# Row batches fetched on two DMA queues: moved to later halves, with the last ones taken between steps

### Which function is being tuned?

```python
# N = 12500 nodes, E = 200000 edges sorted by dst, D = 128, T = 5 edge types
def _round(x, w, b, gamma, beta, src, dst, etype):
    h = relu(_bn(x, gamma, beta))
    h3 = (einsum('nd,od->no', h, w) + b).reshape(N, T, D)
    msg = h3[src, etype]
    return segment_sum(msg, dst, num_segments=N)
h_new = _round(_round(x, w1, b1, ...), w2, b2, ...)         # rounds 0 and 1
x = _layernorm(x + h_new + x)
...
h = x @ W_in                                                # continuous-filter convolution
W_ij = (ssp(f_ij @ Wf1 + bf1) @ Wf2 + bf2) * cutoff
out = segment_sum(h[src] * W_ij, dst)
x = _layernorm(x + ssp(out @ Wo1 + bo1) @ Wo2 + bo2)
```

### What was edited?

The ten groups that aren't gathered by POOL move from halves 60 to 166 to halves 112 to 186. Their number stays ten. The batches that were put over the raw tiles of halves 0 to 3 are put over those of halves 2, 3, 5 and 6, and wait for those to be summed. ACT issues 4 units after each raw tile from tile 32 on (before: 2 from tile 18, 5 from tile 32), then 40 units in one piece after the last raw tile, then 3 after each chunk of nodes. SP issues 80 units of batch 4 at first and 3 beside each chunk. From raw tile 32 on the transform of a raw tile (`raw_made`) is done one half after its transposition (`raw_tile`).

```diff
+import itertools
...
@@ -84,11 +86,12 @@
 RAW_TWICE = 2 * 16
 TURNED = CHUNKS
 RAW_BEFORE = (0, RAW_ITERS[0] * ITER_TILES)
-FETCHED = ((60, 0), (62, 0), (92, 0), (94, 0), (112, 0), (114, 0), (144, 0), (146, 0), (164, 0), (166, 0))
+FETCHED = ((112, 0), (114, 0), (132, 0), (134, 0), (148, 0), (150, 0), (176, 0), (178, 0), (184, 0), (186, 0))
 BATCHES = len(FETCHED) // 2
 SP_BATCHES, ACT_BATCHES = (0, 2, 4), (1, 3)
-ACT_FIRST_RAW = 18
-ACT_UNITS = (2, 5)
+FETCH_HALF = (None, 2, 3, 5, 6)
+ACT_FIRST_RAW, ACT_UNITS = RAW_TWICE, 4
+LATE_FIRST, LATE_UNITS = {4: 80, 3: 104}, 3
 ROW_BYTES = 4 * D
 FIRST_STEPS = BESIDE * STEP_SLOTS
 STEPS = FIRST_STEPS + STEPS_IN[1]
@@ -100,7 +103,7 @@
 CONSTANTS = 18
 assert 0 < LAST_TILES <= GROUP_TILES
 assert ITERS % 2 == 0 and FIRST_ITERS % 2 == 0 and CHUNK_ITERS % 2 == 0
-assert all(2 * n + 2 * n * ITER_TILES - RAW_TWICE + 4 <= 2 * CHUNK_ITERS for n in RAW_ITERS)
+assert all(2 * n + 2 * n * ITER_TILES - RAW_TWICE + 5 <= 2 * CHUNK_ITERS for n in RAW_ITERS)
 assert all(k // GATHER_SLOTS < PAIRS - 1 for k, j in FETCHED)
 assert X_COLS * X_PARTS == N and X_COLS % BN_CHUNK == 0 and GROUPS % 4 == 0
 assert FIRST_STEPS >= STEPS_IN[0] and FIRST_STEPS <= WIDE and HOT <= WIDE and 4 * LOOP4Y == OUT_SLOTS * LOOP8Y == CHUNKS - 1
@@ -205,7 +208,7 @@
             spare[:, at:at + half_cols], spare[:, at + half_cols:at + 2 * half_cols])]
             for spare, at in ((buf_x, RAW_ITERS[0] * ITER_TILES * P), (buf_a, RAW_ITERS[1] * ITER_TILES * P or 3 * WIDE))]
         raw_rows = [c[:, 0:RAW_TILES * P].rearrange("p (t n) -> p t n", n=P) for c in (buf_x, buf_a)]
-        fetched = [[first_batch[:, :]] + [c[:, b * COLS_HALF:(b + 1) * COLS_HALF] for b in range(BATCHES - 1)] for c in (buf_x, buf_a)]
+        fetched = [[first_batch[:, :]] + [c[:, b * COLS_HALF:(b + 1) * COLS_HALF] for b in FETCH_HALF[1:]] for c in (buf_x, buf_a)]
         row_stages = [buf_a[:, i * WIDE:(i + 1) * WIDE] for i in range(6, CHUNKS)] + [
             x_onehot[:, 2, :], x_onehot[:, 3, :], work[:, 8 * WIDE:9 * WIDE], work[:, 9 * WIDE:10 * WIDE],
             edge_rows[:, 3 * WIDE + P:4 * WIDE + P], onehot[:, :, :, :].rearrange("p h t n -> p (h t n)")[:, COLS:COLS + 2 * P]]
@@ -381,7 +384,11 @@
         FETCH_INC = COLS_HALF * 16
 
         def raw_summed(p, i):
-            return RAW_BEFORE[p] // HALF_TILES + (i - 1) + 2
+            return RAW_BEFORE[p] // HALF_TILES + FETCH_HALF[i] + 2
+
+        def late_units(i, m):
+            first = LATE_FIRST[i] if m else 0
+            return range(first + (m - 1) * LATE_UNITS if m else 0, min(P, LATE_FIRST[i] + m * LATE_UNITS))
 
         def fetch_rows(engine, kind, p, i, e):
             rows = table[p].rearrange("(o n) d -> o (n d)", o=1).bitcast(u8)
@@ -399,8 +406,12 @@
                 n = RAW_TWICE + (n - RAW_TWICE) // 2 if n % 2 == 0 else -1
             return n if 0 <= n < RAW_ITERS[p] * ITER_TILES else None
 
+        def raw_made(p, k):
+            t, before = raw_tile(p, k), raw_tile(p, k - 1)
+            return t if t is not None and t < RAW_TWICE else before if before is not None and before >= RAW_TWICE else None
+
         def raw_half(p, k):
-            t = raw_tile(p, k)
+            t = raw_made(p, k)
             return t // HALF_TILES if t is not None and t % HALF_TILES == HALF_TILES - 1 else None
 
         def turns(engine, first, end, rolled=False):
@@ -447,8 +458,12 @@
                         sp.wait_ge(s_raw_agg, raw_summed(p, i))
                     if p:
                         sp.wait_ge(s_acc[0], SUMS + 2 * (FETCHED[2 * i + 1][0] - 2 * RAW_ITERS[0] + 1))
-                    for e in range(P):
+                    for e in late_units(i, 0) if i in LATE_FIRST else range(P):
                         fetch_rows(nc.sync, mybir.EngineType.SP, p, i, e)
+
+            def fetch_late(p, m):
+                for e in late_units(SP_BATCHES[-1], m):
+                    fetch_rows(nc.sync, mybir.EngineType.SP, p, SP_BATCHES[-1], e)
 
             for rnd in range(2):
                 def store_messages(n, q):
@@ -471,6 +486,7 @@
                     fetch_batches(0)
                     for m in range(CHUNKS):
                         store_nodes(TURNED + m, m, y_row_stage)
+                        fetch_late(0, m + 1)
 
             def load_attributes(h, half):
                 sp.dma_start(f_sb[:, h, :], dram["attr"][ds(half * (2 * RBF), 2 * RBF), :]).then_inc(s_f_in[h], 16)
@@ -500,9 +516,10 @@
             store_chunk(0)
             for h in range(2):
                 load_ends(h, h)
-            with sp.Fori(1, CHUNKS_IN - 1) as m:
+            for m in range(1, CHUNKS_IN - 1):
                 sp.wait_ge(s_y, m + 1)
                 load_x(m + 1)
+                fetch_late(1, m)
                 store_chunk(m)
             sp.wait_ge(s_y, CHUNKS_IN)
             load_x(CHUNKS_IN)
@@ -733,6 +750,12 @@
                 nc.scalar.activation(row_stages[m % len(row_stages)][:, 0:blocks * P], ps_node_rows[m % 2][:, 0:blocks * P],
                                      ACT.Copy).then_inc(s_node_staged, 1)
 
+            def fetch_some(rnd, units):
+                for i, e in itertools.islice(sources, units):
+                    if e == 0:
+                        act.wait_ge(s_raw_agg, raw_summed(rnd, i))
+                    fetch_rows(nc.scalar, mybir.EngineType.Activation, rnd, i, e)
+
             for rnd in range(2):
                 feat = buf_x if rnd == 0 else buf_a
 
@@ -755,7 +778,7 @@
                 act.wait_ge(s_setup, FETCH_LINKS)
                 for q in range(SLOTS):
                     act.wait_ge(s_row_out[q], rows_out(rnd, q))
-                sources, taken = [(i, e) for i in ACT_BATCHES for e in range(P)], 0
+                sources = iter([(i, e) for i in ACT_BATCHES for e in range(P)])
                 for t in range(RAW_ITERS[rnd] * ITER_TILES):
                     n = RAW_BEFORE[rnd] + t
                     act.wait_ge(s_raw_turned, n + 1)
@@ -763,12 +786,9 @@
                         act.wait_ge(s_raw_mm, n - 1)
                     nc.scalar.activation(h_stage[:, t % 2, :], ps_raw_turned, ACT.Relu,
                                          bias=bn_shift[:, 0:1], scale=bn_scale[:, 0:1]).then_inc(s_raw_h, 1)
-                    units = ACT_UNITS[t >= RAW_TWICE] if t >= ACT_FIRST_RAW else 0
-                    for i, e in sources[taken:taken + units]:
-                        if e == 0:
-                            act.wait_ge(s_raw_agg, raw_summed(rnd, i))
-                        fetch_rows(nc.scalar, mybir.EngineType.Activation, rnd, i, e)
-                    taken += units
+                    if t >= ACT_FIRST_RAW:
+                        fetch_some(rnd, ACT_UNITS)
+                fetch_some(rnd, P + LATE_FIRST[ACT_BATCHES[-1]] - (RAW_TILES - ACT_FIRST_RAW) * ACT_UNITS)
 
                 for m in range(CHUNKS * (1 - rnd)):
                     cols = min(4, BLOCKS - 4 * m) * P
@@ -777,6 +797,7 @@
                     if n:
                         act.wait_ge(s_node_out, 16 * n)
                     nc.scalar.activation(y_row_stage[:, 0:cols], ps_node_rows[n % 2][:, 0:cols], ACT.Copy).then_inc(s_node_staged, 1)
+                    fetch_some(0, LATE_UNITS)
 
 
             def sum_squares(m, squared):
@@ -803,6 +824,7 @@
 
             for m in turns(act, 0, CHUNKS_IN):
                 deviation(m)
+                fetch_some(1, LATE_UNITS)
 
             def softplus_magnitudes(k):
 
@@ -1289,7 +1311,7 @@
 
             def round_half(p, acc, r, u, h, i, bases, beyond):
                 k = r * 2 + h
-                t = None if beyond else raw_tile(p, k - 1)
+                t = None if beyond else raw_made(p, k - 1)
                 if beyond:
                     ranked = ()
                     build_onehot(p, k + 1, 1 - h)
@@ -1757,7 +1779,7 @@
 
             def aggregate(p, r2, u, h, beyond, between=None, passed=None):
                 r = r2 * 2 + u
-                raw = None if beyond else raw_tile(p, r * 2 + h)
+                raw, made = (None, None) if beyond else (raw_tile(p, r * 2 + h), raw_made(p, r * 2 + h))
                 closing = isinstance(r2, int) and r2 == PAIRS - 1 and 2 * u + h == GATHER_SLOTS - 1
                 slot = 2 * u + h
                 rows_in_slot = gathered[p][slot]
@@ -1792,7 +1814,8 @@
                 else:
                     if raw is not None:
                         turn_raw(p, raw)
-                        transform_raw(p, raw)
+                    if made is not None:
+                        transform_raw(p, made)
                     if raw_half(p, r * 2 + h - 2) is not None:
                         sum_raw(p, raw_half(p, r * 2 + h - 2))
 
```

### What did one profiled run look like?

How to read it: one execution, slowest core, us unless ns; L and a number is a source line. 1 busy time by engine, 2 the same in 40 slices (tenths; PEclk the granted TensorE clock), 3 DMA queues, 4 the chain that set the end, 5 groups by cost and what they waited for, 6 DMA issues and landing times. The chain is left out here.

```text
span 6380.0 us, 90383 instructions
## 1 busy us (share of the span) xinstructions
PE 4196.6 (66%) x18221; PEld 2923.2 (46%) x18221; DVE 3922.3 (61%) x7540; ACT 1636.9 (26%) x3905; POOL 4521.8 (71%) x4709
## 2 busy tenths in 40 slices
PE   8565555554446665555555556777777789999798
PEld 4344443443434444443444444333333346666596
DVE  6665544443335888777766766444334458778698
ACT  4000000000002100000000002666566666666404
POOL 5777777777777777777777776777777777777604
PEclk9656556655557666655555767888888889999899
DMA  9222222222224422222222333333333357777696
GB/s 348 58 55 55 56 55 56 55 55 58 67 66 171 137 55 55 56 55 56 55 55 65 97 91 93 102 102 104 102 104 105 106 172 232 231 233 231 196 315 206
DMA packets 450891, 728.00 MB, mean 114 GB/s; under 512 B 113774, under 2 KB 225967, under 8 KB 449617
## 3 DMA queue, kind: packets, MB, share of 16 engines
q1 hardware_dynamic: 294130, 403.93, 20.4%
q0 software_dynamic: 148032, 316.34, 17.0%
q10 hardware_dynamic: 8192, 2.11, 0.1%
HBM read 509.18 MB, written 212.75 MB: 113 GB/s over the span
## 5 line engine op out<-in xcount | busy, mean ns | idle before, releaser
L640 POOL DMA_INDIRECT edge_rows<-messages,idx_stage x1432 | 1366.4, 954 | 436.8 <-issue 436.2
L1787 PE MATMUL banks<-onehot,edge_rows 128*128 128x128 f32 x2864 | 661.1, 405 | 730.4 <-DMA edge_rows<-messages,idx_stage 730.0
L701 POOL DMA_INDIRECT sorted_rows<-edge_rows,idx_stage x784 | 757.8, 967 | 296.4 <-issue 218.4
L701 POOL DMA_INDIRECT sorted_rows<-buf_a,idx_stage x784 | 757.7, 966 | 284.0 <-issue 233.6
L1787 PEld LDWEIGHTS banks<-onehot,edge_rows 128*128 128x128 f32 x2864 | 578.6, 300 | 816.7 <-DMA edge_rows<-messages,idx_stage 815.5
L640 POOL DMA_INDIRECT buf_a<-messages,idx_stage x727 | 693.2, 954 | 228.0 <-issue 221.2
L640 POOL DMA_INDIRECT buf_x<-messages,idx_stage x727 | 696.5, 958 | 222.3 <-issue 221.2
L764 ACT ACTIVATE h_stage<-banks,bn_shift,bn_scale 128x128 f32<-128x128 f32 x160 | 73.2, 457 | 2453.9 <-PE banks L1720 1989.8
L1919 PE MATMUL banks<-work,buf_a 128*128 128x128 f32 x4744 | 590.2, 278 | 70.8 <-DVE work L1493 36.7
L1535 DVE SCALAR_TENSOR_TENSOR buf_a<-banks,bf,buf_a 128x512 f32<-128x512 f32 x392 | 294.2, 751 | 549.8 <-PE banks L1956 536.1
L1919 PEld LDWEIGHTS banks<-work,buf_a 128*128 128x128 f32 x4744 | 563.4, 193 | 130.2 <-issue 122.3
(11 more groups left out here) (219 smaller groups left out, 7498.2 us busy)
## 6 DMA issues: line engine op xcount, KB each, us to landing
buf_a<-sorted_rows SPq DMA_DIRECT2D x593, 288.0 KB, 3.7
messages<-work SPq DMA_DIRECT2D x196, 320.0 KB, 3.6
buf_a<-dst_rows SPq DMA_DIRECT2D x198, 256.0 KB
first_batch<-messages SPq DMA_DIRECT2D x2048, 0.5 KB
buf_x<-messages ACTq DMA_DIRECT2D x2048, 0.5 KB
buf_x<-messages SPq DMA_DIRECT2D x2048, 0.5 KB
buf_a<-messages ACTq DMA_DIRECT2D x2048, 0.5 KB
buf_a<-messages SPq DMA_DIRECT2D x2048, 0.5 KB
```

The source lines that it names most:

```text
L640: nc.gpsimd.indirect_dma_start(gathered[p][h][:, t, :], None, source, bass.IndirectOffsetOnAxis(ap=idx_stage[:, h, t:t + 1], axis=0),).the ...
L701: nc.gpsimd.indirect_dma_start(sorted_rows, bass.IndirectOffsetOnAxis(ap=idx_stage[:, 2 * u + h, t:t + 1], axis=0), msg_halves[2 * u + h][ ...
L1787: last = nc.tensor.matmul(ps_sums[p][slot][j], rows_in_group[:, t, :], hot[:, j * GROUP_TILES + t, :], start=(t == 0), stop=(t == tiles - 1))
```

### How long did it take before?

| | before |
|---|---|
| median of 3 runs | 6384.24 us (6373.43 to 6389.16) |
| profiled execution, its own time | 6382.05 us |
| its span | 6380.0 us |
| granted TensorE clock, mean of the span | 0.724 |
| PE busy | 4196.6 us (66%) |
| DVE busy | 3922.3 us (61%) |
| ACT busy | 1636.9 us (26%) |
| POOL busy | 4521.8 us (71%) |

### What was predicted before the run?

POOL's gathers bound both rounds and their sums stay, so the gain is about nothing; a possible new POOL wait adds 0 to 10 us to 6384, giving 6387 us, 8 times in 10 between 6370 and 6410.

### What happened to the run time?

New time over old: 1.0014, so close to no change.

The kernel after takes 6392.69 us (median of 32 runs, 6375.89 to 6405.31), beside 6383.8 us for the kernel before (median of 32 runs, 6371.05 to 6402.55). The ratio is 1.0014, with a 95% interval of 1.0007 to 1.0020: about 9 us slower. Single executions of either kernel spread over some 30 us, so the two profiled ones, 12 us apart, show where time went and not how much on average.

A forecast was written before the change was run, and what follows sets the result against it.

The forecast's parts named there:

- the gathers of GpSimd (POOL) bound both rounds: In both rounds, 1443 gathers at 0.952 us plus 0.30 us of issue make 1807 us, unchanged, so about no gain.
- never: Before the change, POOL is never held up by DVE, PE or a buffer; its only other wait is 6.5 us.
- PE's wait on ACT between transposing and transforming raw tiles: In the rounds, the change removes these waits, but on engines with slack: DVE busy 139 of 200 us, PE 106.
- this chain: Round 1: ACT issues 44 units after the last raw tile, DVE waits for the first deviation, POOL lives on its slots.
- hides just about, or costs up to 10 us once: Round 1: POOL's reserve just about covers DVE's wait on ACT, or POOL loses up to 10 us once.
- ACT's piece: After the last raw tile ACT issues 4 and then 40 units, 44 x 3.6 = 159 us, from half 136 on.
- DVE's wait: Round 1: DVE wants the first deviation at half 150, some 20 to 25 us before ACT is free.
- POOL's reserve: Round 1: four slots give POOL about 30 us, less the 5 us of a skipped group.
- two banks of node rows: Round 0: two banks of node rows hide the same burst of ACT's issuing.
- The late units: 3 units in 11 us fit into an iteration's 20 us; batch 4 is complete some 2 halves before half 184.
- its way to 6415 us: Strongest opposite case: DVE's stall, the backlog and a late last batch hold POOL 30 us or more; slower by over 0.3%: 0.17.

### Why was the prediction right on the time, and where its sum was off?

**What bounds the rounds.** The prediction held that the gathers of GpSimd (POOL) bound both rounds, and that their number stays, so nothing is gained. That was right: with 1443 gathers in each round before and after, the median gather takes 952 ns in both (DVE's staged indices held POOL up for 2.1 us in all before, where the prediction said never), and everything behind the last gather of round 1 takes 2447.1 us before and 2447.4 us after. PE did gain what the change gives it, and it bought nothing. In both rounds together PE's wait on ACT between transposing and transforming raw tiles fell from 197.9 us to 35.3 us (these are the two kernels' lines of the waits, before and then after):

```profile
PE banks L1724 <- ACT h_stage L764: 197.9, 160, 7.8
```

```profile
PE banks L1746 <- ACT h_stage L787: 35.3, 64, 0.7
```

Its waits for gathered rows grew meanwhile: at the matmuls that sum a half they came to 1440.4 us before and 1576.2 us after.

**The main cause of the loss.** In round 1, after the last raw tile, ACT issues 44 units (8 DMAs of 0.5 KB each), 352 DMAs, without a break for 156.37 us. Only then does it compute the first square root for the chunks of nodes. DVE waits 33.0 us for that, stages no indices meanwhile, and POOL stands still for 10.3 us, once. With 5 units issued after each raw tile instead of 4, so that nothing was left to issue in one piece in round 1, POOL's wait was gone, round 1's gathers took 1814.0 us instead of 1826.1 (before: 1813.7), and the ratio to the kernel before was 0.9999 (0.9990 to 1.0008) instead of 1.0014. With 12 units more in the piece POOL waited 53.2 us, the kernel took 6434.57 us and the ratio was 1.0084 (1.0068 to 1.0099). The cause is shown from both sides.

**The mechanism and its price.** The prediction named this chain and gave it "hides just about, or costs up to 10 us once". It forecast 6387 us, 3 us above the kernel before; the measured 10.3 us lie at the high end of what it allowed, and the median at 6392.69. Three terms of its sum can be compared.

- ACT's piece was put at 159 us (44 units of 3.6 us, which is 158) and took 156.37, 3.55 us a unit.
- DVE's wait was put at 20 to 25 us and took 33.0. This is the term that was off: the prediction counted from the beginning of half 136 (a half is 8 tiles of edges, 10.05 us of gathers), but the last raw tile is transposed after PE's sums of that half, so ACT starts about one half nearer to DVE's need at half 150. From ACT's last raw tile at 3379.59 us to DVE's stop at 3505.5 us it was 126 us, which is 13 halves of 10.05 us less the 5 us of a skipped group; the prediction's way of counting gives 14 halves less 5 us, 136 us.
- POOL's reserve was put at four slots, "about 30 us", less 5 us for a skipped group, so 25 us; it was 33.0 - 10.3 = 22.7 us. From DVE's stop POOL went on gathering for 31.2 us (to 3536.62 us), but DVE needed another 8 us after the square root before it staged indices again (3538.49 to 3546.44 us).

The two errors point the same way and together make the difference between "hidden" and 10.3 us.

**Why the reserve was just too short.** The change also put fetched groups into halves 148 and 150, where POOL skips 4 gathers each, 5 us. The first brings DVE to its stop sooner, the second brings POOL to the missing indices sooner. With those two groups in halves 156 and 158 instead and ACT's piece untouched, DVE still waited 28.0 us, POOL at most 0.3 us, and the ratio was 1.0001 (0.9992 to 1.0010). The loss needs both: the long piece, and groups skipped just before and just after DVE stops.

**Round 0.** The prediction said that two banks of node rows hide the same piece there. They did, nearly: ACT was held 156.5 us by issuing there too, PE waited 6.1 us for a bank, and POOL's waits on staged indices stayed at 0.8 us and less. DVE's waits of round 0 show none on ACT.

**The late units.** The prediction said that the units taken beside the chunks of nodes, 3 in 11 us, fit between them and that the last batch is complete in time, with a late batch as part of its way to 6415 us. In the kernel after the 24 DMAs of 3 units took 9.4 to 11.0 us, and no engine shows a wait on fetched rows.

**The raw tiles a half apart.** With the transform put back into the half of the transposition, POOL still waited 9.5 us and the ratio was 1.0011 (1.0001 to 1.0020). This part plays no role in the result.

**What stays open.** About 2 us of round 1's 12.4 are not in that wait. They lie in the gathers themselves: the same 1443 kept POOL busy for 1377.1 us instead of 1374.7, though as many of them (13) took over 0.97 us as before; those 13 were longer. With the two groups moved and POOL not waiting, round 1 still took 1816.1 us, 2.4 us more than before, and without the piece 0.3 us more. What makes those gathers longer wasn't tried, and one profile of each kernel can't tell it from chance.

The Trainium skill, "DMA: Bandwidth & Descriptors", section "Issuing engines are not separate DMA queues", says that the time a sequencer takes to initiate a DMA is usually small relative to the DMA itself. How long a DMA of 0.5 KB itself takes no row read here shows. What the trace shows is that the issue times add up on the engine that issues: 156.37 us for 352 DMAs, 0.44 us each, in which ACT computed nothing.

### What carries over to other kernels?

An engine that issues many small DMAs is occupied while it issues them, though its busy share doesn't show it (in the kernel after, ACT counts as busy for 1.1 of the 138 us from 3400 to 3538 us). Before placing such a block, ask for the next instruction of that engine that another engine waits for, count the time to it from the end of the work ahead and not from its beginning, and cut the block into pieces that fit between two such steps. A queue of prepared work covers a wait only up to what is left in it when the producer stops, less what the producer must do before it adds again. Here four halves were staged ahead, of which 31.2 us were left, and 22.7 us of the wait were covered. That cover shrinks wherever the consumer skips work; beyond it 42.3 us more of waiting cost 42.9.

### What did the runs show of the hardware?

A DMA of 0.5 KB with an address from registers cost ACT 0.44 us to issue (352 in 156.37 us, eight to each loading of addresses); this hardly depended on how long the piece was (32 in 13.68 us, 0.43 each). And POOL's 1.26 us a gather did not change measurably while ACT was issuing all the time: between 3524 and 3536 us, with ACT's DMAs going and DVE and PE standing still, the gathers started 1.25 to 1.26 us apart, as in the kernel before between 3400 and 3440 us, where ACT issued nothing.
